# One conditional-residual kernel: half of the second T matrix is issued from ScalarE's queue

### What does this kernel compute?

```python
def reference(x, itok_B_1_98, L0_cond_T):
    def _L0_cond_ref(x, fwd_steps, T):
        Tb = T[fwd_steps - 1]
        return jnp.einsum('bij,bjk->bik', Tb, x)
    x = x + _L0_cond_ref(x, itok_B_1_98, L0_cond_T)
    return x
```

### Which lines change?

Partition groups 2 and 3 of T of matrix 1 are issued by ScalarE instead of SyncE, after ScalarE's rounding of the third quarter of x of matrix 0. ScalarE waits for the index load's semaphore and reads the index from SBUF into a register. The two DMAs count on a semaphore of their own, for which GpSimd waits once, ahead of its loop; its waits on the counter of slot 1 are lowered by the two groups. In SyncE's order x of matrix 1 follows groups 0 and 1 directly.

```diff
--- before.py
+++ after.py
@@ -128,6 +128,7 @@
 
         mask_built = sem("mask_built")
         T_ready = sem("T_ready")
+        T_upper_loaded = sem("T_upper_loaded")
         Tt_ready = sem("Tt_ready")
         x_hi_ready = sem("x_hi_ready")
         x0_right_loaded = sem("x0_right_loaded")
@@ -179,10 +180,11 @@
 
             def add_identity(s, loads):
 
-                pool.wait_ge(T_loaded[s], T_MOVED * loads)
+                pool.wait_ge(T_loaded[s], T_MOVED * loads - (T_MOVED // 2 if s else 0))
                 mask = diagonal_mask[:].rearrange("p (a s) -> p a s", s=D // BLK)
                 nc.gpsimd.tensor_tensor(own_diagonal(s), own_diagonal(s), mask, ALU.add).then_inc(T_ready, 1)
 
+            pool.wait_ge(T_upper_loaded, MOVED * G // 2)
             with pool.Fori(0, TURNS) as turn:
                 for s in range(SLOTS):
                     add_identity(1 - s, turn + 1)
@@ -199,8 +201,8 @@
                 sp.dma_start(x_sb[s][:], x_rows[bass.ds(b, 1)].rearrange("o p c k -> (o p) c k")
                              ).then_inc(x_loaded[s], 16)
 
-            def load_T(t, s):
-                for g in range(G):
+            def load_T(t, s, groups=range(G)):
+                for g in groups:
                     sp.dma_start(T_sb[s][lanes(g)], T_cols[t, g].rearrange("o a h n -> (o a) h n")
                                  ).then_inc(T_loaded[s], 16)
 
@@ -230,7 +232,7 @@
                              ).then_inc(T0_loaded[r], 16)
                 if r == 0:
                     sp.dma_start(x_sb[0][:, halves(1)], x0_rows[:, halves(1)]).then_inc(x0_right_loaded, 16)
-            load_T(picked(1), 1)
+            load_T(picked(1), 1, range(G // 2))
             load_x(1, 1)
             reload(2, 0, used_before=False)
             reload(3, 1)
@@ -424,6 +426,7 @@
             nc.scalar.dma_start(x_sb[0][:, halves(0)], x0_rows[:, halves(0)]).then_inc(x_loaded[0], 16)
             act.wait_ge(x_loaded[0], MOVED)
             round_x(0, 0)
+            act.wait_ge(itok_loaded, MOVED)
             act.wait_ge(T0_transposed, 1)
             nc.scalar.copy(Tt_hi[0][:, 0, 0], Tt0_ps(0)[:, 0]).then_inc(Tt0_hi_parts_ready, 1)
             act.wait_ge(T0_transposed, 3)
@@ -432,6 +435,11 @@
             nc.scalar.copy(Tt_hi[0][:, 0, 3], Tt0_ps(0)[:, 3]).then_inc(Tt_hi_ready, 1)
             act.wait_ge(x0_right_loaded, MOVED)
             nc.scalar.copy(x_hi[0][:, 2], x_sb[0][:, 2]).then_inc(x0_hi_2_ready, 1)
+            t = act.value_load(itok_sb[0:1, 1:2], min_val=1 - K, max_val=K)
+            t = bass.ds((t + (K - 1)) % K, 1)
+            for g in range(G // 2, G):
+                nc.scalar.dma_start(T_sb[1][lanes(g)], T_cols[t, g].rearrange("o a h n -> (o a) h n")
+                                    ).then_inc(T_upper_loaded, 16)
             round_T0(1)
             take_first(0)
             round_T0(2)
```

### What did one profiled run look like?

How to read it: one execution, slowest core, us unless ns; L and a number is a source line. 1 busy time by engine, 2 the same in 40 slices (tenths; PEclk the granted TensorE clock), 3 DMA queues, 4 the chain that set the end, 5 groups by cost and what they waited for, 6 DMA issues and landing times.

```text
span 187.6 us, 2702 instructions
## 1 busy us (share of the span) xinstructions
PE 182.6 (97%) x818; PEld 151.0 (81%) x818; DVE 139.8 (75%) x162; ACT 102.1 (54%) x164; POOL 14.1 (7%) x29
## 2 busy tenths in 40 slices
PE   7999999899999999999999999999999999999993
PEld 7778888588888888888888888888888888888883
DVE  0725969999796969888796987879697987879000
ACT  4335637483845557383754638375555838475221
POOL 4121010101010010201001010100101010100000
PEclk9999999999999999999999999999999999999999
DMA  4999999999999999999999999999999999650523
GB/s 138 351 219 395 210 292 188 353 256 350 287 319 299 247 377 210 391 215 358 254 303 317 259 338 222 368 244 314 304 285 340 231 368 228 242 229 0 241 95 112
DMA packets 38231, 50.40 MB, mean 269 GB/s; under 512 B 1618, under 2 KB 32594, under 8 KB 34514
## 3 DMA queue, kind: packets, MB, share of 16 engines
q1 hardware_dynamic: 37810, 49.68, 96.9%
q10 hardware_dynamic: 416, 0.66, 1.0%
HBM read 33.55 MB, written 16.78 MB: 268 GB/s over the span
## 4 chain that ended last, share of the span: by engine, by line
PE 80%; issue 6%; DMA 4%; DVE 3%; SPq 3%; POOL 1%; ACT 0%; POOLq 0%; DVEq 0%
PE acc_ps L265 79%; DMA T_sb<-in_L_cond_T_dram 4%; DVE Tt_sb L469 2%; PE acc_ps L294 2%; DVE x_lo L477 1%; SPq L204 1%; SPq L229 1%; DMA itok_sb<-in_itok_B_dram 1%; SPq L195 1%; DVE Tt_lo L484 1%; POOL T_sb L184 1%; SPq L232 0%; ACT y_sb L460 0%; POOLq L186 0%; DVEq L489 0%
## 5 line engine op out<-in xcount | busy, mean ns | idle before, releaser
L265 PE MATMUL acc_ps<-x_hi,Tt_hi 128*128 128x512 f32 x252 | 93.4, 390 | 0.2 <-ACT Tt_hi L395 0.2
L265 PE MATMUL acc_ps<-x_lo,Tt_hi 128*128 128x512 f32 x252 | 91.1, 390 | 0.9 <-DVE x_lo L477 0.9
L469 DVE STREAM_TRANSPOSE Tt_sb<-T_sb 128x512 f32<-128x512 f32 x60 | 65.4, 1114 | 8.8 <-POOL T_sb L184 8.8
L265 PE MATMUL acc_ps<-x_hi,Tt_lo 128*128 128x512 f32 x252 | 70.5, 390 | 0.0
L265 PEld LDWEIGHTS acc_ps<-x_hi,Tt_hi 128*128 128x128 f32 x252 | 47.3, 188 | 11.1 <-ACT Tt_hi L395 1.0
L265 PEld LDWEIGHTS acc_ps<-x_lo,Tt_hi 128*128 128x128 f32 x252 | 47.2, 188 | 10.8 <-DVE x_lo L477 1.3
L400 ACT CAST Tt_hi<-Tt_sb 128x512 fp32r<-128x512 f32 x60 | 37.2, 619 | 33.2 <-DVE Tt_sb L469 33.2
L265 PEld LDWEIGHTS acc_ps<-x_hi,Tt_lo 128*128 128x128 f32 x252 | 47.1, 188 | 9.9 <-DVE Tt_lo L502 0.3
L484 DVE TENSOR_TENSOR Tt_lo<-Tt_sb,Tt_hi 128x512 fp32r<-128x512 f32 x60 | 40.5, 675 | 16.4 <-ACT Tt_hi L400 15.0
L390 ACT CAST x_hi<-x_sb 128x1024 fp32r<-128x1024 f32 x31 | 32.5, 1051 | 29.8 <-DMA out_dram<-y_sb 28.2
L410 ACT COPY y_sb<-acc_ps 128x512 f32<-128x512 f32 x59 | 34.4, 583 | 9.0 <-PE acc_ps L265 9.0
(11 more groups left out here) (27 smaller groups left out, 18.3 us busy)
## 6 DMA issues: line engine op xcount, KB each, us to landing
T_sb<-in_L_cond_T_dram SPq DMA_DIRECT2D x60, 256.0 KB, 7.5
x_sb<-in_x_dram SPq DMA_DIRECT2D x15, 1024.0 KB, 8.2
out_dram<-y_sb SPq DMA_DIRECT2D x15, 1024.0 KB, 10.4
T_rows<-in_L_cond_T_dram SPq DMA_DIRECT2D x4, 256.0 KB, 4.5
out_dram<-y_sb SPq DMA_DIRECT2D x3, 256.0 KB, 2.5
x_sb<-in_x_dram ACTq DMA_DIRECT2D x1, 512.0 KB, 3.3
x_sb<-in_x_dram SPq DMA_DIRECT2D x1, 512.0 KB, 4.1
out_dram<-y_sb SPq DMA_DIRECT2D x1, 128.0 KB, 1.9
```

Of the source, the lines that this page charges most:

```text
L265: return nc.tensor.matmul(acc_ps[s][:, r], T_part[s][:, r, c], x_part[s][:, c], start=first, stop=last)
L469: nc.vector.transpose(Tt_sb[:, r].rearrange("p c (a h) -> p h c a", a=BLK), T_sb[s][:, r::C].rearrange("p h (n c) -> p h c n", n=BLK)).the ...
```

### How long did it take before?

| what | before |
|---|---|
| time, median of 3 runs | 188.4 us |
| time of the profiled execution | 189.66 us |
| its span | 187.6 us |
| TensorE matmul busy | 182.6 us (97%) |
| VectorE busy | 139.8 us (75%) |
| ScalarE busy | 102.1 us (54%) |
| DMA, mean rate | 269 GB/s |
| TensorE waits on other engines, first 45 us | 1.0 (zeroed operand), 0.9 (low part of x), 0.2 (high part of T) us |
| granted TensorE clock | 1.00 |

### Did it help?

The edit cost 4.6% of the run time.

The changed kernel took 197.44 us (median of 10 runs, 196.81 to 199.4); the kernel before took 190.05 us over the 10 runs made beside it (187.96 to 200.57). The ratio is 1.0455, with a 95% interval of 1.0398 to 1.0513: slower by four to five per cent. A few of the runs of before were far above its median; the ratios here are of undisturbed runs, the raw medians of all. The profiled execution took 197.53 us, its span is 195.7 us (187.6 before).

The account below looks back on a forecast made before the run. TensorE, busy 97% of the span, was taken to bound the kernel; a possible gain on its 0.89 us wait, with the 0.2 us late start swallowed, summed to 0 to -0.4 us: 188.2 us, range 187.2 to 189.5.

Parts of the forecast that it names:

- The queues are full: DMA engines, shares 1.07 and 1.14: earlier issue brings T of matrix 2 no earlier landing; at best TensorE's 0.89 us wait goes.
- ScalarE's two issues end at about 10.2 us: Index read and two issues between ScalarE's casts: TensorE starts row 1 of stage 0 some 0.2 us late, swallowed by later wait.
- The sum is 0 to -0.4 us: Whole kernel: TensorE's 0.89 us wait at 34.19 us may shrink, the 0.2 us late start is swallowed; net 0 to -0.4 us.
- The way to slower: Groups 2 and 3 queue late among packets of x; VectorE does T of matrix 1 first; TensorE loses about 1 us, 189.4 us.

### Why was the prediction wrong?

The prediction was 188.2 us, in a range of 187.2 to 189.5; measured were 197.44 us (190.05 us for the kernel before, in the runs beside it). **The main cause:** half of T of matrix 1 (its groups 2 and 3, on ScalarE's queue) came to stand behind the 1 MB of x of matrix 1 and then shared the DMA engines with the loads of matrix 2, so that all of T of matrix 1 was ready at 23.99 us instead of 15.85 us, and TensorE stood idle for 7.1 us. Ready means here that GpSimd had all of it and began to add the identity. When only the issue of x of matrix 1 was put back behind ScalarE's two, T was ready at 15.46 us and the kernel took 188.46 us, 1.0008 of before. When instead everything of matrix 2 was held back until the two groups had landed, T was ready at 18.68 us (one execution, 193.88 us).

- *The queues are full, so T of matrix 2 lands within some tenths of where it did, and at best the wait of 0.89 us for it goes.* T of matrix 2 was ready at 26.08 us instead of 27.00, 0.9 us sooner and so more than some tenths. The wait went, but TensorE came to that place some 9 us later (7.1 us of idle time and 1.9 us at the lower clock), so this says nothing of a gain. With x of matrix 1 put back behind ScalarE's issues, T of matrix 2 was ready at 25.51 us and the kernel was as fast as before, not faster.
- *ScalarE's two issues end at about 10.2 us and delay TensorE by some 0.2 us.* They ended at 9.72 us, ahead of ScalarE's next cast at 9.92 us, and TensorE began the second row of matrix 0 at 10.56 us (10.63 before). No cost.
- *The sum is 0 to -0.4 us.* This step failed. The argument that the bytes ahead of T of matrix 2 are the same looks only at what comes last; other bytes had been moved ahead of T of matrix 1, and its own deadline was left out of the sum. It was ready at 15.85 us and had to be by about 16.9 us (an estimate: in the changed kernel TensorE ran out of other work at 19.13 us, and went on 2.26 us after T was ready). So there was 1 us to spare, and T came 8.1 us later.
- *The way to slower: groups 2 and 3 are issued about 2 us later, T of matrix 1 is ready 2 us later, 1 us is lost, 189.4 us.* The mechanism, a late turn among the packets of x, was right as far as it went; its size was off, 8.1 us where 2 us were priced. The issues ended only 0.4 us later than SyncE's had (9.72 and 9.33 us); the harm came from x of matrix 1, now issued ahead at 7.86 us, and from the loads of matrix 2, issued while the two groups were still waiting. Two terms were missing. While rows of x passed, from 15.5 to 17.5 us, ScalarE's queue moved 96 packets beside 87 of SyncE's, but these were 0.05 and 0.70 MB. After that 756 of its 1,056 packets had still to share the engines with T of matrix 2. With x of matrices 1 and 2 cut into rows of 2 KB, T was ready at 20.73 us and the kernel took 194.98 us; but the loads of matrix 2 were issued later in that run too, so it does not show what the row size alone is worth.
- *The clock* was in no term. After the idle time TensorE was granted 0.50, and its busy time rose by 1.9 us. With filler products in the wait the clock stayed at 1.00 and the kernel took 194.93 us, although T was as late as in the changed kernel (24.04 us).

The Trainium skill, DMA: Bandwidth & Descriptors, section "Queues, rings and completion order", says that each DMA engine goes round-robin between its queues "at *packet* granularity". From 15.5 to 20 us this trace agrees (87 to 96 packets from 15.5 to 17.5 us, 457 to 462 from 18 to 20 us). The counts do not show it from 14 to 16 us (74 to 181), nor from 8.25 to 13.5 us, when ScalarE's queue had been given its first load and moved nothing; and no run shows whether a packet of the trace is that page's packet.

The same page of the Trainium skill, section "Issuing engines are not separate DMA queues", says that issuing from several engines only saves the sequencer's time. The trace agrees on what was saved: SyncE spent 1.51 us on T of matrix 1 instead of 3.00. The loss comes from the order.

On the clock, the Trainium skill, TensorE: Matmul & The Clock Gate, section "What's actually happening", says that the throttled state is the default and activity releases it; the granted clock of 0.50 after the idle stretch, and 1.00 with filler products, agree.

What stays open: on SyncE's queue alone, behind x of matrix 1, T was ready at 22.18 us and the kernel took 196.5 us. If the 1 MB of x costs the same there as over two queues, it explains 2.8 us of this delay of 6.3. The row blocks of T of matrix 0 were late as well (the last at 11.91 us, 10.82 before), and TensorE began the second row of matrix 0 at 11.28 us. With matrix 2 held back T was ready at 19.99 us (one execution), so part seems to be what follows in the queue, but no run shows by what mechanism. Open too is why ScalarE's queue moved nothing for 5 us: with matrix 2 held back it began after 2.5 to 3 us, though x of matrix 1 stood ahead there as well.

### What carries over to other kernels?

Moving an issue to another engine's queue also moves it in the order in which the DMA engines serve it; write down for each load when it must be there, not only for the one whose wait shows today. A load of short rows that is needed soon should be issued ahead of loads of long rows: beside rows of 8 KB it moved about one row of 512 bytes for each (96 beside 87). Holding the later loads back, or cutting the long rows, got T in sooner here (18.68 and 20.73 us instead of 23.99), but only the order brought the kernel's time back. And price an idle stretch of TensorE above its length, by the products that run at the lower clock after it.

### What did the runs show of the hardware that was not expected?

- Two busy queues moved nearly equal numbers of packets for 4.5 us, whatever their size: 96 that held 0.05 MB beside 87 that held 0.70 MB from 15.5 to 17.5 us. It is no rule for every stretch: it was 181 to 74 from 14 to 16 us, and with x in rows of 2 KB 377 to 174 from 12 to 14 us.
- A load on the other queue did not start at once. Issued at 8.25 us, its first packets showed in 13.5 to 14 us. Issued at 8.05 us, they showed in 10.5 to 11 us, when groups 0 and 1, issued before it on SyncE's queue, were nearly through: with x of matrix 1 still unissued, and also with x of matrix 1 ahead of it but the loads of matrix 2 held back. So what SyncE issues after it seems to matter for its start; no run shows why.
- In one queue, loads issued behind T of matrix 1 seem to have delayed it, by 2.2 us between two single executions (22.18 and 19.99 us).
